# Row sums of a conditioned graph-attention layer: one wide matmul or four of 32 output columns

## The diff under test

The sum matmul becomes four, each with 32 columns of ones as weights and one graph's 108 columns, so that graph b's sums land in output rows 32b to 32b+31 of columns 0 to 107. The one-hot matrix becomes block-diagonal: graph b's block is rows 32b to 32b+31 by its own 108 columns, written by one VectorE operation each; the rest is set to zero once by GpSimd. The conditions are spread to fit: graph i lies in row (i mod 4) x 32 + i div 4, its low part 8 rows further, and an extra column of `ind` holds -1 for low rows, by which one operation over all 128 rows makes the low parts. The 640-row part keeps its full-width sums with the new row order.

```diff
-                nc.tensor.matmul(ps[:, 0:REST], ones[:], x_sum[:], start=True, stop=True).then_inc(sums_done, 1)
+                for b in range(GB):
+                    mm = nc.tensor.matmul(ps[b * 32:(b + 1) * 32, 0:R], ones[:, 0:32], x_sum[:, b * R:(b + 1) * R],
+                                          start=True, stop=True)
+                mm.then_inc(sums_done, 1)
...
                 else:
                     dve.wait_ge(kv_mm, NKV)
-                nc.vector.scalar_tensor_tensor(
-                    out=onehot[:, 0:REST].rearrange("p (b r) -> p b r", b=GB),
-                    in0=main_bank(("sum", g, 0))[:, 0:REST].rearrange("p (b r) -> p b r", b=GB), scalar=0.0,
-                    in1=ind[:, g * GB:(g + 1) * GB].unsqueeze(2).broadcast_to([P, GB, R]),
-                    op0=ALU.not_equal, op1=ALU.mult).then_inc(onehot_done, 1)
+                    dve.wait_ge(blank_ready, 1)
+                for b in range(GB):
+                    rows = slice(b * 32, (b + 1) * 32)
+                    mk = nc.vector.tensor_scalar(onehot[rows, b * R:(b + 1) * R], main_bank(("sum", g, 0))[rows, 0:R], 0.0,
+                                                 ind[rows, g * GB + b:g * GB + b + 1], ALU.not_equal, ALU.mult)
+                mk.then_inc(onehot_done, 1)
...
-            nc.vector.tensor_tensor(cvec[B:2 * B, :], bank[7][B:2 * B, :], cvec[B:2 * B, :].bitcast(F32), ALU.subtract
-                                    ).then_inc(cond_split, 1)
+            nc.vector.scalar_tensor_tensor(out=cvec[:], in0=cvec[:].bitcast(F32), scalar=low_row[:, 0:1], in1=bank[7],
+                                           op0=ALU.mult, op1=ALU.add).then_inc(cond_split, 1)
...
+            pool.wait_ge(kv_mm, NKV)
+            nc.gpsimd.memset(onehot[:, 0:REST].bitcast(F32), 0.0).then_inc(blank_ready, 1)
...
+        _row = _i % GB * 32 + _i // GB
+        for _low in range(2):
+            member[_row + _low * G, _i] = 1.0
+            cond4[:, _row + _low * G] = cond[_i]
+        member[_row + G, B] = -1.0
```

More of the change, by code:

```diff
@@ L46, in cond_gat_kernel @@
         ones = sb("ones", [P, P])
-        ind = sb("ind", [P, B])
+        ind = sb("ind", [P, B + 1])
+        low_row = ind[:, B:B + 1]
         cond_sb = sb("cond_sb", [P, FC, P])
@@ L101, in cond_gat_kernel @@
         stored = [sem(f"stored{k}") for k in range(2)]
-        ones_ready = sem("ones_ready")
+        ones_ready, blank_ready = sem("ones_ready"), sem("blank_ready")
         v_zeroed, w_zeroed, w_preset = sem("v_zeroed"), sem("w_zeroed"), sem("w_preset")
@@ L760, in kv_mark @@
                     in0=bank[6 + h][:, 0:KH].rearrange("p (m b) -> p m b", b=B), scalar=0.0,
-                    in1=ind[:].unsqueeze(1).broadcast_to([P, M // 2, B]),
+                    in1=ind[:, 0:B].unsqueeze(1).broadcast_to([P, M // 2, B]),
                     op0=ALU.not_equal, op1=ALU.mult).then_inc(kv_onehot, 1)
@@ L1177, in pair_columns @@
         return a.reshape(D, HP, 2, 32, F).transpose(4, 1, 2, 0, 3).reshape(F, D * F)
-    member = _np.zeros((128, B), _np.float32)
+    member = _np.zeros((128, B + 1), _np.float32)
+    cond4 = _np.zeros((F, 128), _np.float32)
     for _i in range(B):
-        member[_i, _i] = member[B + _i, _i] = 1.0
-    cond4 = _np.zeros((F, 128), _np.float32)
-    cond4[:, :B] = cond.T
-    cond4[:, B:2 * B] = cond.T
+        _row = _i % GB * 32 + _i // GB
[3 more added lines that the diff above has]
+        member[_row + G, B] = -1.0
     flipped = _np.arange(HP) // 2 % 2
```

## What the kernel has to compute

```python
row_zero = v.sum(-1) == 0
q_exp = where(row_zero[..., None], 0.0, q[:, None, :])
self_feat = concatenate([v, q_exp], -1) @ W_self.T + b_self
for d in range(2):                       # adjacency and its transpose, first 20 nodes as keys
    aff = einsum('bnhd,bmhd->bnhm', qh, kh) / sqrt(32)
    w = softmax(where(cond_adj > 0, aff, NEG) + label_bias)
    output += einsum('bnhf,hgf->bnhg', einsum('bnhm,bmf->bnhf', w, kv), Wout) + bout
return v + relu(output)
```

## Baseline

| | |
|---|---|
| median of 3 runs | 433.44 us (431.68 to 435.35) |
| the profiled execution | 431.65 us, its span 429.9 us |
| mean granted clock of TensorE | 0.985 |
| busy: PE, DVE, POOL, ACT | 404.6, 293.7, 257.5, 187.8 us |
| chain that ended last | PE 83%, DMA 5%, DVE 4%, POOL 3% |

### One profiled run, no edit

The page is one execution under the profiler, slowest core; times in us unless marked ns, Lnnn a source line. Parts: engine busy times, 40 slices in busy tenths (PEclk is TensorE's granted clock), DMA queues, the critical chain, the costliest instruction groups (busy, mean ns, idle before and its releaser), DMA issues.

```text
span 429.9 us, 11237 instructions
## 1 busy us (share of the span) xinstructions
PE 404.6 (94%) x4820; PEld 338.2 (79%) x4820; DVE 293.7 (68%) x394; ACT 187.8 (44%) x298; POOL 257.5 (60%) x205
## 2 busy tenths in 40 slices
PE   8998999879999999999999999999999999989922
PEld 8788988667888778877977787778778877979921
DVE  3684325137407886888688858877886888686986
ACT  5447290363435434643454265336334543543310
POOL 5361026150426994798479578946984794666752
PEclk9999999999999999999999999999999999999985
DMA  8860181642160045414422450445045211402213
GB/s 250 285 228 2 55 328 37 196 147 85 41 172 4 26 114 151 122 64 132 137 83 91 139 164 19 136 112 167 26 132 174 81 50 58 137 5 88 92 52 118
DMA packets 36113, 48.37 MB, mean 113 GB/s; under 512 B 8792, under 2 KB 21080, under 8 KB 36064
## 3 DMA queue, kind: packets, MB, share of 16 engines
q1 hardware_dynamic: 36064, 47.66, 35.8%
HBM read 35.32 MB, written 11.01 MB: 108 GB/s over the span
## 4 chain that ended last, share of the span: by engine, by line
PE 83%; DMA 5%; DVE 4%; POOL 3%; SPq 2%; issue 2%; ACT 1%; ACTq 0%; POOLq 0%
PE psum L355 24%; PE psum L356 22%; PE psum L357 22%; PE psum L491 7%; PE psum L510 4%; DMA v_dram<-v_out 3%; DMA adj_b<-in_adj_dram 2%; PE psum L460 2%; PE psum L449 1%; POOL kv_lo L1030 1%; DMA xk_raw<-in_xkT_dram 1%; DVE wk_lo L752 1%; PE psum L405 1%; POOL s L1039 1%; SPq L301 1%
## 5 line engine op out<-in xcount | busy, mean ns | idle before, releaser
L355 PE MATMUL psum<-sf_hi,wq_hi 128*128 128x512 f32 (+1 forms) x288 | 108.9, 378 | 0.9 <-DVE sf_lo L817 0.8
L356 PE MATMUL psum<-sf_lo,wq_hi 128*128 128x512 f32 (+1 forms) x288 | 105.6, 367 | 0.0
L357 PE MATMUL psum<-sf_hi,wq_lo 128*128 128x512 f32 (+1 forms) x288 | 105.3, 366 | 0.0
L643 ACT ACTIVATE qT<-psum,bq_c 128x512 f32<-128x512 f32 (+1 forms) x72 | 46.0, 641 | 96.2 <-PE psum L357 95.7
L355 PEld LDWEIGHTS psum<-sf_hi,wq_hi 128*128 128x128 f32 x288 | 54.2, 188 | 15.8 <-issue 5.4
L996 POOL TENSOR_TENSOR x_lo<-x_raw,x_hi 128x864 fp32r<-128x864 f32 x16 | 38.0, 2378 | 44.5 <-ACT x_hi L600 44.5
L357 PEld LDWEIGHTS psum<-sf_hi,wq_lo 128*128 128x128 f32 x288 | 54.3, 189 | 9.0
L356 PEld LDWEIGHTS psum<-sf_lo,wq_hi 128*128 128x128 f32 x288 | 54.3, 189 | 7.8
L828 DVE STREAM_TRANSPOSE s<-psum 128x1024 f32<-128x1024 f32 x32 | 39.1, 1228 | 29.6 <-PE psum L491 29.6
L1056 POOL TENSOR_TENSOR w<-s,t_red 128x640 f32<-128x640 f32 x32 | 40.7, 1276 | 27.2 <-DVE t_red L844 27.2
L1039 POOL TENSOR_TENSOR s<-s,comb 128x640 f32<-128x640 f32 x32 | 49.8, 1558 | 8.9 <-DVE s L828 8.6
(11 more groups left out here) (90 smaller groups left out, 759.8 us busy)
## 6 DMA issues: line engine op xcount, KB each, us to landing
x_res<-in_xT_dram SPq DMA_DIRECT2D x32, 256.0 KB, 2.7
out_dram<-x_res SPq DMA_DIRECT2D x32, 256.0 KB, 2.9
x_raw<-in_xrT_dram SPq DMA_DIRECT2D x16, 432.0 KB, 4.3
adj_a<-in_adj_dram SPq DMA_DIRECT2D x8, 440.0 KB, 4.1
adj_b<-in_adj_dram SPq DMA_DIRECT2D x8, 440.0 KB, 4.0
v_dram<-v_out SPq DMA_DIRECT2D x20, 128.0 KB, 2.1
v_bd<-v_dram SPq DMA_DIRECT2D x32, 80.0 KB
stage<-in_WkT_dram SPq DMA_DIRECT2D x8, 256.0 KB, 4.5
```

Of the source, the lines that this page charges most:

```text
L355: nc.tensor.matmul(ps, a_hi(c), b_hi(c), start=(c == 0), stop=False)
L356: nc.tensor.matmul(ps, a_hi(c), b_lo(c), start=False, stop=False)
L357: mm = nc.tensor.matmul(ps, a_lo(c), b_hi(c), start=False, stop=(close and c == FC - 1))
L643: nc.scalar.activation(qT[:, hp, toks], main_bank(("query", g, o))[:, 0:toks.stop - toks.start], ACT.Identity, bias=bq_c[:, hp:hp + 1]).th ...
```

## Expected

The prediction took TensorE to bound the steady loop. Six sums saving 3.0 us, plus 0.3 us for the second, less 0.5 us of VectorE time, gave 2.8 us off 433.4: 430.7 us, range 428.8 to 433.6 us.

## Measured

Change in run time: +1.6%.

| | before | changed |
|---|---|---|
| median | 434.39 us (6 runs) | 440.81 us (438.71 to 442.02, 6 runs) |
| ratio to before | | 1.0165, 95% interval 1.0133 to 1.0198 |
| profiled execution, its span | 431.65 us, 429.9 us | 440.66 us, 438.8 us |
| mean granted clock | 0.985 | 0.982 |
| start of the third sum, of the eighth | 136.57, 336.46 us | 137.74, 344.78 us |

(The median of before is the one beside the runs of the changed kernel; one of those six, 655.6 us, is a disturbed run that the ratio leaves out.) The changed kernel is slower by 1.65%. Of the 8.9 us by which the two spans differ, 207.04 - 199.89 = 7.15 us arise in five groups of the loop, 1.2 us ahead of them and 0.6 us behind.

A forecast was written before the change was run, and what follows sets the result against it.

The forecast's parts named there:

- TensorE bounds the loop, so its time removed shortens the run.: Steady loop: PE busy 94%, 83% of the wait chain; removing PE time shortens the run unless VectorE falls behind.
- Four column groups run side by side; 0.3 us, 0.5 us saved.: Row sum on PE: eight 108-column passes take 0.3 us, not 0.82 us; six of eight sums save 3.0 us.
- Four VectorE operations cost 0.5 us more.: One-hot matrix on VectorE: 0.60 us becomes about 1.1 us, four operations of some 0.25 to 0.3 us each.
- It is on the path only for the first group; elsewhere the matrix is needed a whole group later.: VectorE's longer one-hot work: its 0.5 us counts once, in the first group, and nothing in the others.
- The strongest way to the other side: 437.5 us: Matmuls run serially, saving nothing, and the longer VectorE chain delays score transposes 0.5 us in each of eight groups.
- The sum itself: Whole kernel: 3.0 + 0.3 - 0.5 = 2.8 us off 433.4 us, stated as 430.7 us.
- The first group.: First sum: no gain, PE waits 2.20 us for the late one-hot matrix; VectorE's extra 0.5 us is on the path.

The follow-up runs named there:

- second profile: The changed kernel unaltered, run again on one chip beside the wide sum with four VectorE operations: 437.34 us, ratio 1.0103 to the kernel before.
- the three kernels that lost nothing: Changed kernel with one VectorE operation for the one-hot matrix, 0.9994; changed kernel with the store ahead of the edge terms, 0.9990; kernel before with that move, 1.0009.

## Looking back

### Why the prediction was wrong

**The main cause.** The kernel became 1.65% slower (1.03% on another chip) because VectorE needs 1.34 us in place of 0.60 us for a group's one-hot matrix, and this delay goes round a loop of waits outside TensorE that had almost no slack. In a second profile of the changed kernel a turn of that loop takes 40.4 us; without the 0.74 us it would be about 39.7 us (an estimate), beside the 40.0 us that TensorE needed for a group before. The links are these: VectorE's edge terms come later, so in SyncE's queue the store of the group's second result goes out later, so its slot of `x_res` is reloaded later, so GpSimd's fourth result, ScalarE's fill of the next self features, the scores and the next one-hot matrix are late too. With one VectorE operation in place of four the ratio to the kernel before was 0.9994; with four operations and that store moved ahead of the edge terms it was 0.9990.

**"TensorE bounds the loop, so its time removed shortens the run."** TensorE does pace the kernel before, and the two kernels just named show it in the five groups from the third to the eighth sum (198.4 and 198.1 us against 199.9 us, so 0.3 to 0.4 us a group); in their whole time, at ratios of 0.9994 and 0.9990, no gain can be told from nothing. It doesn't hold for the changed kernel, whose chain of waits is 24% TensorE. There the narrow sums' saving is hidden: with the wide sum put back and the four VectorE operations kept, the kernel took 437.46 us beside 437.34 us for the changed kernel.

**"Four column groups run side by side; 0.3 us, 0.5 us saved."** Right in kind and nearly in size. The eight passes hold TensorE for 0.32 us where the wide pair held it for 0.82 us, but the changeover to narrow tiles, 0.1 us, now comes ahead of them, so the saving is 0.4 us at that place. The Trainium skill, "TensorE: Matmul & The Clock Gate", section "Why this matters for your kernels", says that matmuls whose output fills few partitions (M below 128) run concurrently when each output starts at its own group of 32 PSUM partitions. The trace agrees: the starts of the two wide passes are 0.36 us apart (the pair lasts 0.89 us, each pass 0.53 us), a quarter of which is 0.09 us for 108 columns; eight narrow passes took 0.32 us, where one after another they would need an estimated 8 x 0.09 = 0.72 us.

**"Four VectorE operations cost 0.5 us more."** They cost 0.74 us more (1.34 against 0.60 us): an operation of 32 rows and 108 columns lasts 0.31 to 0.34 us, and the next starts only when it has ended, so each takes 0.33 us and not 0.25 to 0.3 us. The term was scaled from one of 320 columns.

**"It is on the path only for the first group; elsewhere the matrix is needed a whole group later." This is the step that failed.** The question asked was when TensorE needs the matrix. The one to ask was what else VectorE does after it: in order, within the same group, the edge terms. They were put at nothing. From the end of the one-hot work to the start of their spreading it took 19.1 us in both kernels (178.61 to 197.71, and 181.77 to 200.91 us), so the delay was passed on in full. The trace of before had the warning: SyncE's reload of `x_res` was issued at 205.23 us and the GpSimd operation that needs it started at 207.88 us, 2.65 us later, while such transfers take 2.7 us in the median; in one group of five it was the last thing waited for. TensorE was busy without a gap, yet the loop beside it was within about 1% of TensorE's 40.0 us.

**"The strongest way to the other side: 437.5 us", by serial matmuls and a later score transpose.** The changed kernel's medians were 440.81 and 437.34 us, so the second met this time, but by luck: the matmuls weren't serial, and the 0.5 us a group wasn't one on score transposes. What TensorE came to wait for was mainly the low part of the self features, 6.3 us in six waits in the first profile. (The sum itself, 433.4 - 2.8 us, gives 430.6 us and not 430.7 us.)

**The first group.** A TensorE wait there was rightly put on the path: it grew from 2.20 to 3.17 us, by 0.97 us where 0.5 us had been put down.

**What stays open.** In the first profile of the changed kernel five groups took 7.15 us longer, in the second 2.2 us. Two groups of the first have a VectorE product of the edge terms of 3.56 us in place of 1.53 us, 2 x 2.03 = 4.1 us, which would account for most of the difference; why it struck that execution and not the others isn't known. Of the 6.4 us by which the second profile's span is longer than that of before, 3.7 us lie ahead of the third sum, 2.2 us in the five groups and 0.5 us behind. The loop is shown for the five groups alone; how much of the stretch ahead of them is its doing isn't shown, since the third sum also came 0.3 to 2.6 us later in the three kernels that lost nothing. Nor was it tried whether other delays on the loop, such as a later spreading by SyncE, would do the same as VectorE's.

### What to carry to other kernels

An engine at 100% in the loop doesn't say that the others have slack: look at each wait that ends within a few tenths of a microsecond of another, above all where a transfer's landing and an engine's result release the same instruction. When a change makes an operation longer on an engine that isn't the bottleneck, follow that engine's own program on from it, to the next thing that a queue with an order of its own (here SyncE's stores and loads) waits for. And count instructions: splitting one matmul in four was a gain on TensorE, splitting the VectorE operation that reads it was not, and a broadcast read of the narrow result kept the first without the second, though the gain, 0.3 us a group, was too small to show in the whole time.

### What the runs showed of the hardware

Small VectorE operations. One operation of 128 rows and 432 columns from PSUM took 0.60 us, one of 32 rows and 108 columns 0.325 us: a quarter of the columns and of the rows for over half of the time. Four in a row didn't overlap: they started 0.32 to 0.34 us apart, each when the one before had ended. The Trainium skill, "VectorE: DVE Perf Modes", section "The TRN2 errata — SBUF-src ops pay a fixed extra latency per instruction", advises large tiles, since operations with their source in SBUF pay a fixed time each, and many small ones pay it many times. The rows here show the same for operations that read PSUM.

VectorE and GpSimd against each other. In the changed kernel's first profile a product of the edge terms took 3.56 us:

```profile
235.56 3.56 DVE L783 TENSOR_TENSOR adj_a<-adj_a,wb_r 128x880 f32<-128x880 int32 x1
```

Beside it GpSimd ran without a pause:

```profile
234.89 1.27 POOL L1052 TENSOR_TENSOR s<-s,t_red 128x640 f32<-128x640 f32 x1
236.13 2.05 POOL L1001 TENSOR_TENSOR x_lo<-x_raw,x_hi 128x864 fp32r<-128x864 f32 x1
```

In the next group the product took 1.54 us from 278.59 us, and GpSimd's operation, from 279.15 us, 2.90 us in place of 2.05 us. In each of these two groups one of the two waited for the other; which one did moved 2 us on or off VectorE. The Trainium skill, "SBUF — State Buffer", section "SBUF: two separate sides", says that the two engines share a pair of ports as an exclusive lock held for a whole instruction (on VectorE's side one with two inputs in SBUF, as this product is), and that the loser is blocked. The times agree: GpSimd's subtraction ended at 236.13 + 2.05 = 238.18 us, and VectorE was done 0.94 us after that. In the next group it was done at 280.13 us, 0.93 us after the end of the GpSimd operation ahead of the subtraction (277.92 + 1.28 us), so there too it had waited, but for one operation and not for two. In the first group, with GpSimd idle, the product took 1.07 us.

TensorE's clock after the first group's wait. The granted clock of the changed kernel from 95 to 100 us, after a wait of 3.25 us, in its second profile (window, length, busy times of PE, PEld, DVE, ACT and POOL, granted clock, DMA share, GB/s):

```profile
95.00:100.00 5.00, 5.00 (x19) 4.63 (x19) 0.67 (x1) 3.61 (x7) 1.33 (x4) 0.66 0.46 154
```

The kernel before with the early store, after a wait of 2.39 us:

```profile
95.00:100.00 5.00, 5.00 (x19) 4.67 (x18) 1.28 (x2) 4.02 (x7) 1.22 (x4) 0.66 0.56 187
```

A mean of 0.66 means that part of the stretch was granted 1.2 GHz and part 2.4 GHz. In the first profile of the changed kernel the same stretch had 1.00 after a wait of 3.17 us. The kernel before had 1.00 there too, after 2.20 us. So a wait of 2.2 to 3.3 us is sometimes followed by the lower clock and sometimes not, with either kernel. It may be one of the reasons why the third sum started anywhere from 136.6 to 140.3 us in these profiles; that was not tested. The scatter, 3.7 us, is larger than the gain of 2.8 us that was forecast.
